# Expert inputs by scatter into fixed regions: routing, row movement and weight splitting rearranged in a decoder layer

## The edit

- A DRAM table gets a fixed region of 1,024 rows for each of the 16 experts. A row is 272 values: the token's 256 and 16 more, which hold where the result row goes for each expert. In the projection phase 17 DMAs on ScalarE's queue fill the whole table with empty rows; the staging of the first queries waits for them, since the fill's source is the query tile.
- A token's slot is its expert's region plus its count among earlier tokens, so it needs no block starts. Pool sends each tile's rows with four indirect DMAs, 32 in all, tiles 0 to 5 first. The one-hot inversion goes.
- Blocks are read with plain DMAs by SyncE, which loads each block's address from a register value. Three small VectorE operations per block (`target_rows`) pick the result rows out of the 16 extra values.
- Logits of tiles 0 to 5 move to the end of the attention phase; routing is done for tiles 0 to 5 and then for 6 and 7.
- The shared weights and those of experts 0 to 9, 11, 13 and 15 are split on VectorE; Pool splits those of 10, 12 and 14 during the blocks.
- TensorE loads the weight address of the next block behind the first product of this one.

```diff
-NBC = NB + NB % 2
+RW = D + E
+NO_ROW = 2.0 * TOPK * T
...
+        fill = Q[0][:, 0:RW]
...
             sp.wait_ge(s_rot, 2 * NPAIR)
+            sp.wait_ge(com.s_fill, 16 * E + 16)
             stage_q(sp, QR, Q[0][:].rearrange("p (a n) -> p a n", a=2), 0, s_qk[0])
...
+            nc.gpsimd.memset(fill[:, 0:D], 0.0)
+            nc.gpsimd.memset(fill[:, D:RW], NO_ROW).then_inc(com.s_empty, 1)
...
+            def no_rows(e):
+                act.wait_ge(com.s_empty, 1)
+                nc.scalar.dma_start(table[e * T:(e + 1) * T, :].rearrange("(p n) w -> p n w", p=P),
+                                    bc(fill, 1, T // P)).then_inc(com.s_fill, 16)
+
             for c in range(2, NW):
                 if c < NW - 1:
                     act.wait_ge(s_proj, 4 * (c - 1))
                 high_half(c)
+                if c == NW - 1:
+                    nc.scalar.dma_start(table[E * T:E * T + P, :], fill).then_inc(com.s_fill, 16)
+                for e in (range(2 * c - 4, 2 * c - 2) if c < 8 else range(c + 4, c + 5)):
+                    no_rows(e)
...
-            for g, tiles in enumerate(com.groups):
-                sp.wait_ge(f_xn, tiles.stop)
-                sp.dma_start(tab[tiles.start * P:tiles.stop * P, :].rearrange("(t p) d -> p t d", p=P), XN3[g]
-                             ).then_inc(com.s_tab, 16)
...
-                for m, (hi, lo) in enumerate((com.up_at, com.dn_at)):
-                    if at(i, r, N_SHARED + 2 + m):
-                        pool.wait_ge(f_shi, m + 1)
-                        nc.gpsimd.tensor_tensor(com.W[:, lo], com.shared_raw[m][:], as_f32(com.W[:, hi]), ALU.subtract)
-                for e in range(EARLY):
-                    if at(i, r, N_EXPERT + 2 + e):
-                        expert_low(nc.gpsimd, pool, com, e, com.s_wlo)
...
+                    if at(i, r, N_LOGITS[g] + 1 - g):
+                        act.wait_ge(f_logits, g + 1)
+                        nc.scalar.activation(com.ex[:, tiles.start:tiles.stop, :].rearrange("p t e -> p (t e)"),
+                                             ps_y[:, tiles.start * E:tiles.stop * E], ACT.Exp, scale=-1.0
+                                             ).then_inc(f_exp, 1)
...
+                for m, (hi, lo) in enumerate((com.up_at, com.dn_at)):
+                    if at(i, r, N_SHARED + 4 + 2 * m):
+                        dve.wait_ge(f_shi, m + 1)
+                        nc.vector.tensor_tensor(com.W[:, lo], com.shared_raw[m][:], as_f32(com.W[:, hi]), ALU.subtract)
...
+                    if at(i, r, N_LOGITS[g]):
+                        if g == 0:
+                            pe.wait_ge(f_glo, 1)
+                            pe.wait_ge(s_res, NT)
+                        else:
+                            pe.wait_ge(f_exp, 1)
+                        pe.wait_ge(f_xlo, g + 1)
+                        for t in tiles:
+                            for kc in range(KC):
+                                last = split3(nc.tensor, ps_y[:, t * E:(t + 1) * E], com.xnT, com.gw,
+                                              (slice(None), kc, slice(t * P, (t + 1) * P)), (slice(None), kc),
+                                              kc == 0, kc == KC - 1)
+                        last.then_inc(f_logits, 1)
...
+            def rows_in(b):
+                if b >= 3:
+                    sp.wait_ge(b_xT, b - 2)
+                    sp.wait_ge(b_dst, b - 2)
+                e = min(b, E - 1)
+                at = nc.sync.value_load(owner_i[0:1, 1, b:b + 1], min_val=P * b,
+                                        max_val=T * e + P * min(b - e, T // P))
+                sp.dma_start(xg[:, b % 3, :], table[bass.ds(at, P), :]).then_inc(b_in[b % 3], 16)
+
+            for e in range(EARLY, DVE_LOW):
                 expert(e)
-            sp.wait_ge(s_xn, 2)
-            sp.dma_start(tab[last_tiles.start * P:T, :].rearrange("(t p) d -> p t d", p=P), xn[:]
-                         ).then_inc(com.s_tab, 16)
-            sp.wait_ge(com.s_tab, 48)
-            sp.wait_ge(s_inv, 1)
-            for e in range(8, 12):
-                expert(e)
+            sp.wait_ge(s_owner, 1)
+            sp.wait_ge(s_sent, 16 * TOPK * NT)
+            for b in range(3):
+                rows_in(b)
             sp.wait_ge(f_down, NT)
-            for e in range(12, E):
-                expert(e)
+            for b in range(3, NB):
+                if b - 3 + DVE_LOW < E:
+                    expert(b - 3 + DVE_LOW)
+                rows_in(b)
...
             norm_power(nc, pool, last_tiles, len(com.groups), mhalf, nt, com.s_var, com.s_pow)
-            nc.gpsimd.memset(hs[:, :, SH:NSC * P], 0.0)
-            nc.gpsimd.memset(hb[:, :, INTER:2 * P], 0.0)
             nc.gpsimd.memset(sel[:, NT, :], 0.0)
             nc.gpsimd.memset(ones[:], 1.0)
+            nc.gpsimd.memset(start[:, E:E + 1], float(2 * P * NB))
             for c in cum:
-                last = nc.gpsimd.memset(c[:, :, 0:8], 0.0)
-            last.then_inc(s_zero, 1)
-            for e in range(EARLY, POOL_LOW):
-                expert_low(nc.gpsimd, pool, com, e, com.s_wlo)
-            pool.wait_ge(s_const, 32)
-            pool.wait_ge(s_lane, 1)
-            for t in range(NT // 2, NT):
+                nc.gpsimd.memset(c[:, :, 0:8], 0.0)
+            nc.gpsimd.memset(hs[:, :, SH:NSC * P], 0.0)
+            nc.gpsimd.memset(hb[:, :, INTER:2 * P], 0.0).then_inc(s_zero, 1)
+
+            def send(t):
                 for r in range(TOPK):
-                    j = t * TOPK + r
-                    last = nc.gpsimd.tensor_scalar(com.onehot[:, t, r, :], iota, lane[:, j:j + 1], None, ALU.is_equal)
-                last.then_inc(s_lane_hot, 1)
-
-            def rows_in(b):
-                if b >= 3:
-                    pool.wait_ge(b_xT, b - 2)
-                nc.gpsimd.indirect_dma_start(
-                    out=xg[:, b % 3, :], out_offset=None, in_=tab,
-                    in_offset=bass.IndirectOffsetOnAxis(ap=src_i[:, 1, b:b + 1], axis=0)).then_inc(b_in[b % 3], 16)
+                    nc.gpsimd.indirect_dma_start(
+                        out=table, out_offset=bass.IndirectOffsetOnAxis(ap=place_i[:, t, r:r + 1], axis=0),
+                        in_=com.xrow[:, t, :], in_offset=None, bounds_check=E * T - 1, oob_is_err=False
+                    ).then_inc(s_sent, 16)
 
             def rows_out(b):
+                pool.wait_ge(b_dst, b + 1)
                 pool.wait_ge(b_y, b + 1)
                 nc.gpsimd.indirect_dma_start(
                     out=rows, out_offset=bass.IndirectOffsetOnAxis(ap=dst_i[:, b:b + 1], axis=0),
                     in_=yb[:, b % 3, :], in_offset=None, bounds_check=TOPK * T - 1, oob_is_err=False
                 ).then_inc(b_out[b % 3], 16)
 
-            pool.wait_ge(com.s_tab, 48)
-            pool.wait_ge(s_src, 1)
-            for b in range(3):
-                rows_in(b)
-            pool.wait_ge(s_dst, 1)
-            for n in range(NB + 4):
-                if n + 3 < NB:
-                    rows_in(n + 3)
-                if n >= 4:
-                    rows_out(n - 4)
+            pool.wait_ge(com.s_fill, 16 * E + 16)
+            pool.wait_ge(s_place, 1)
+            for t in range(NT - 2):
+                send(t)
+            pool.wait_ge(s_place, 2)
+            for t in last_tiles:
+                send(t)
+            for b in range(NB):
+                rows_out(b)
+                if b in POOL_LATE:
+                    expert_low(nc.gpsimd, pool, com, POOL_LATE[b], s_even)
...
+            def ranking(ts, part):
+                n = ts.stop - ts.start
+                body = slice(8, 8 + E)
+                dve.wait_ge(s_sel, part + 1)
+                then(nc.vector.tensor_copy(cum[0][:, ts, body], sel[:, ts, :]))
+                for i, s in enumerate((1, 2, 4, 8)):
+                    x, y = cum[i % 2], cum[(i + 1) % 2]
+                    then(nc.vector.tensor_tensor(y[:, ts, body], x[:, ts, body], x[:, ts, 8 - s:8 + E - s], ALU.add))
+                then(nc.vector.tensor_tensor(rank[:, ts, :], cum[0][:, ts, body], sel[:, ts, :], ALU.mult))
+                nc.vector.scalar_tensor_tensor(com.xrow[:, ts, D:RW], rank[:, ts, :], float(T),
+                                               bc(token[:, ts], 2, E), ALU.mult, ALU.add)
+                then(nc.vector.tensor_tensor(oh[:, ts], bc(rank[:, ts, :], 2, TOPK), bc(bc(ranks, 1, n), 3, E),
+                                             ALU.is_equal))
+
+            def placing(ts, part):
+                n = ts.stop - ts.start
+                dve.wait_ge(s_counts, part + 1)
+                then(nc.vector.tensor_tensor(base[:, ts, :], counts[:, ts, :], bc(region, 1, n), ALU.add))
+                then(nc.vector.tensor_tensor(tmp[:, ts], oh[:, ts], bc(base[:, ts, :], 2, TOPK), ALU.mult))
+                then(nc.vector.tensor_reduce(place[:, ts, :], tmp[:, ts], AX.X, ALU.add))
+                nc.vector.tensor_copy(place_i[:, ts, :], place[:, ts, :]).then_inc(s_place, 1)
...
```

(234 more changed lines are left out.)

209 lines of the change are left out of this document (97 added, 112 removed).

## What the kernel has to compute

```python
scores = sigmoid(xf @ gate_w.T) + expert_bias          # 1024 tokens, 16 experts
gidx = top_k(scores.reshape(T, 4, 4).max(-1), 2)       # two of four groups
idx = top_k(masked_to_groups(scores), 4)               # four experts per token
w = take(sigmoid_scores, idx); w = w / w.sum(-1)
y = sum_e w[t, e] * ((silu(xf @ w1[e]) * (xf @ w3[e])) @ w2[e])
z = (silu(xf @ sw1) * (xf @ sw3)) @ sw2                # shared expert, every token
x = x + y + z
```

## Where the time went without the edit

| | us |
|---|---|
| median of three runs (lowest, highest) | 504.91 (503.58, 505.26) |
| the profiled execution: its own time | 506.48 |
| its span in the trace | 504.4 |
| TensorE busy | 409.8 (81%) |
| VectorE (DVE) busy | 351.3 (70%) |
| Pool busy | 242.6 (48%) |
| ScalarE (ACT) busy | 197.9 (39%) |

### One profiled run, no edit

How to read it: one execution, slowest core, us unless ns; L and a number is a source line. 1 busy time by engine, 2 the same in 40 slices (tenths; PEclk the granted TensorE clock), 3 DMA queues, 4 the chain that set the end, 5 groups by cost and what they waited for, 6 DMA issues and landing times. The chain is left out here.

```text
span 504.4 us, 8538 instructions
## 1 busy us (share of the span) xinstructions
PE 409.8 (81%) x2537; PEld 360.1 (71%) x2537; DVE 351.3 (70%) x768; ACT 197.9 (39%) x465; POOL 242.6 (48%) x228
## 2 busy tenths in 40 slices
PE   1999996799999999999962796665887998899920
PEld 0788885689989889888851696654776887787810
DVE  6899996477788889879768527983875444443437
ACT  1211212334546455556473133310674444444410
POOL 4199993123323222223228402442588777777620
PEclk9999997999999999999976578888799999999975
DMA  4333204455424425100090340006522333323257
GB/s 135 125 127 87 58 26 104 100 134 129 111 63 110 104 52 111 45 0 12 4 324 1 94 173 1 0 0 261 220 68 91 97 95 101 73 75 85 67 178 238
DMA packets 39715, 48.92 MB, mean 97 GB/s; under 512 B 22172, under 2 KB 30751, under 8 KB 39424
## 3 DMA queue, kind: packets, MB, share of 16 engines
q1 hardware_dynamic: 35168, 38.10, 26.2%
q0 software_dynamic: 4512, 10.37, 7.2%
HBM read 29.57 MB, written 8.26 MB: 75 GB/s over the span
## 5 line engine op out<-in xcount | busy, mean ns | idle before, releaser
L722 POOL TENSOR_TENSOR probabilities<-probabilities,row_inv 128x512 f32<-128x512 f32 x32 | 33.4, 1044 | 113.2 <-DVE row_inv L869 113.2
L1222 POOL DMA_INDIRECT rows_in<-token_rows,row_source x47 | 49.9, 1061 | 33.9 <-issue 12.5
L1228 POOL DMA_INDIRECT expert_rows<-rows_out,row_target x47 | 50.2, 1067 | 16.7 <-issue 13.7
L750 ACT ACTIVATE probabilities<-probabilities 128x512 f32<-128x512 f32 x32 | 20.2, 631 | 64.2 <-DVE probabilities L861 64.2
L124 PE MATMUL ps_first<-experts,rows_T_hi 128*128 (+1 forms) x94 | 35.8, 381 | 11.3 <-issue 8.2
L124 PE MATMUL ps_y<-wo_hi,out_T_hi 128*128 128x256 f32 x128 | 40.3, 314 | 0.0
L125 PE MATMUL ps_y<-wo_lo,out_T_hi 128*128 128x256 f32 x128 | 36.0, 282 | 0.0
L126 PE MATMUL ps_y<-wo_hi,out_T_lo 128*128 128x256 f32 x128 | 36.0, 281 | 0.0
L965 PE MATMUL ps_outT<-probs_T,v_blocks 128*128 128x256 f32 x128 | 34.5, 393 | 1.3 <-DVE out_T_lo L839 1.3
L943 PEld LDWEIGHTS ps_scores<-k_blocks,q_tile 128*128 128x128 f32 x256 | 34.3, 195 | 1.6 <-issue 0.2
L1444 DVE TENSOR_TENSOR gated<-ps_first,silu 128x176 f32<-128x176 f32 x47 | 16.0, 340 | 27.1 <-ACT silu L1281 27.1
(11 more groups left out here) (249 smaller groups left out, 1276.4 us busy)
## 6 DMA issues: line engine op xcount, KB each, us to landing
expert_raw<-in_experts SPq DMA_DIRECT2D x16, 608.0 KB, 8.1
q_tile<-q_rotated SPq DMA_DIRECT2D x64, 128.0 KB, 2.4
ranked_rows<-expert_rows SPq DMA_DIRECT2D x4, 1024.0 KB, 6.8
w_raw<-in_wqk SPq DMA_DIRECT2D x10, 256.0 KB, 2.9
v<-in_wo SPq DMA_DIRECT2D x2, 1024.0 KB, 5.2
k_blocks<-k_rotated SPq DMA_DIRECT2D x64, 32.0 KB, 1.9
v_blocks<-v SPq DMA_DIRECT2D x32, 64.0 KB, 2.2
x<-in_x SPq DMA_DIRECT2D x4, 256.0 KB, 3.5
```

The lines of the kernel that those rows point to most:

```text
L722: nc.gpsimd.tensor_tensor(e, e, bc(ri[:, q % 4, :], 2, SEQ), ALU.mult).then_inc(s_norm, 1)
L750: nc.scalar.activation(EX[:, r % 4, :, :], EX[:, r % 4, :, :], ACT.Exp, scale=SCALE).then_inc(s_exp, 1)
L1222: nc.gpsimd.indirect_dma_start(out=xg[:, b % 3, :], out_offset=None, in_=tab, in_offset=bass.IndirectOffsetOnAxis(ap=src_i[:, 1, b:b + 1], ...
L1228: nc.gpsimd.indirect_dma_start(out=rows, out_offset=bass.IndirectOffsetOnAxis(ap=dst_i[:, b:b + 1], axis=0), in_=yb[:, b % 3, :], in_offse ...
```

## Timing with the edit

Slower: a run takes 0.86% more time than it did.

The changed kernel takes 509.13 us (median of 12 runs, 507.19 to 513.60), the kernel before 504.54 us (503.58 to 506.87) on the same chip. The ratio is 1.0086 (95% interval 1.0062 to 1.0111): slower by 0.9%, outside the forecast range of 477 to 505 us and on the other side. The profiled execution took 509.09 us, its span is 507.3 us.

A forecast was written before the change was run, and what follows sets the result against it. The prediction took the path through attention's end, 32 scatters on Pool, then TensorE itself in the blocks. Its sum was 505 - 15 - 5 + 2 + 4 = 491, shaded to 490 us for a shorter tail, range 477 to 505 us.

The forecast's parts named there:

- The fill was charged 4 us: Projections: 17 DMAs write 18.0 MB, needing 45 to 60 us beside existing traffic while query staging waits; 4 us added.
- The end of attention: Attention's end: taking the splits off Pool, so VectorE no longer waits, removes about 7 us, although six tiles' logits move there.
- Blocks from 345 us, 15 us sooner: Attention to expert blocks: 32 Pool scatters replace one-hot products and gathers; blocks start 15 us sooner, attention's 7 us included.
- 5 us less in the blocks by moving the address load: The 47 blocks: moving TensorE's weight address load may hide half of its 0.27 us idle per block, 5 us less.
- The 2 us charged for VectorE's work: Expert blocks: VectorE's added work gives 2 us back.
- The way to the other side: Fill: row-sized writes well below 297 GB/s start attention 25 us late, giving 511 us; slower overall had chance 0.13.

## Looking back

### Why the prediction was wrong

The forecast was 490 us, the measured time 509.13 us. The main cause is the fill of the scatter table: its 18.0 MB run beside the projections and delay the first attention by 10.9 us. With 2.9 MB filled in its place the kernel took 497.97 us, 11.2 us less. The second is the place of the late weight splits in the block loop: with those of experts 10 to 15 all on VectorE behind blocks 4 to 9 it took 501.03 us, 8.1 us less. With both it took 489.29 us. In the terms of the forecast's sum, the fill cost 6.9 us more than charged, the gain up to the first block was 6.3 us in place of 15, and the blocks gained 0.2 us in place of 3: together 18.4 us, and the miss is 19.1 us. So the fill is the largest cost that was measured, and the gain up to the first block is the largest error in the sum.

- **The fill was charged 4 us and cost 10.9 us.** The forecast priced how long the writes take, 45 to 60 us, against the wait that staging of the queries has for them. That length was about right: from the first issue at 23.15 us to the last landing at 86.58 us it is 63 us, with full engines that moved 355 GB/s from 24 to 80 us. The cost comes in elsewhere. While the DMA engines were full, SyncE took 10.92 and 13.57 us to issue two groups of eight key stagings (5.37 and 5.17 us before), and ScalarE waited 7.01 us behind two of its own fills. SyncE's weight loads stand behind the key stagings in its program, so they were issued late (the last of the query and key weights at 64.75 us, before 53.57 us) and landed in 6.3 us (2.9 us before). VectorE, which splits the weights and makes the rotation products of the queries, waited 10.2 us for ScalarE's casts, and TensorE was busy 47.43 of 56 us from 24 to 80 us, before 51.79 us. The wait for the fill was not what ended last: staging started 0.03 us after Pool's last rotation. With a sixth of the writes the long issues, the slow loads and the delay all went; no run tells the share of the held issue from that of the slower loads.
- **The end of attention: right.** It was put at 7 us less, once Pool's splits are gone. From staging to the expert phase the kernel took 199.70 us, before 205.88 us: 6.2 us less. The norm of two tiles took 0.73 us in place of 5.55 us.
- **Blocks from 345 us, 15 us sooner: wrong by a misread row.** The forecast took the product at 360.13 us for the first block's. It is the third's; the first began at 353.89 us, so the same terms promised 8.9 us and not 15. The stage from the start of the expert phase to the first block was 68.96 us before, and the estimate of the new one (17 us to the first position, 43 us of scatters, 7 us for landing, load and transposes) was a stage of 67 us. It came out at 68.81 us. The terms held: 17.2 us to the first scatter at 306.92 us, 45.4 us for 32 of them, 6.2 us from there to the first product. What was wrong is the gain: 32 scatters in a row on one engine cost what the one-hot products and gathers had cost, and 0.2 us of saving is left. The last scatters were waited for: VectorE was idle for 11.58 us ahead of the first block's rows, and TensorE was busy 5.16 of the last 20 us (340 to 360 us).
- **5 us less in the blocks by moving the address load: seen in the later blocks, lost in the first 16.** From block 16 on (blocks are numbered from 0) a block takes 2.392 us, before 2.608 us, 6.5 us less over 30 blocks. (The forecast's 2.55 us per block counts from the misread row too; from the first block to the last it was 2.69 us.) TensorE's gaps ahead of a block's first product add up to 7.3 us there before and to none after, which fits the moved load. Pool's halved load fell in the same stretch, and no run parts the two. The 2 us charged for VectorE's work didn't foresee what happened: the first 16 blocks took 51.69 us, before 45.40 us. Two things were overlooked. The splits of experts 14 and 15 end 0.24 and 0.30 us ahead of the blocks that wait for them, so TensorE was idle for 2.68 and 3.05 us, and behind these idle times its granted clock was 0.71 from 400 to 420 us, part of which ran at the lower of its two levels (1.2 GHz). With no such wait, in the kernel with all late splits on VectorE, it was 1.00 from 365 to 401 us. With the same splits only moved up on the same engines, the first 16 blocks took 44.73 us. And Pool's three splits hold up VectorE's new small operations, 0.17 us alone, up to 3.22 us beside a split, behind which TensorE waited 1.89 us; with Pool's splits gone the first 16 blocks took 40.91 us.
- **The way to the other side was named, by a wrong mechanism.** The forecast said that attention could start 25 us late, if row-sized writes ran well below 297 GB/s. They didn't; attention started 10.9 us late with the engines full at 355 GB/s. That the time still came out near the 511 us named for that case is luck.

The slowing of VectorE by Pool is also told by the Trainium skill, in "SBUF — State Buffer", section "Who interferes with whom": a VectorE instruction with two SBUF inputs contends with a GpSimd instruction that reads SBUF, one with at most one SBUF input and outside the 2-port modes doesn't. The trace agrees. During Pool's split from 386.03 to 388.87 us, VectorE's timeline in the changed kernel has these rows:

```profile
386.11 0.43 DVE L1491 TENSOR_TENSOR gated_T_lo<-ps_gated_T,gated_T_hi 128x256 fp32r<-128x256 f32 x1
386.66 0.42 DVE L1498 TENSOR_TENSOR rows_T_lo<-ps_routing,rows_T_hi 128x256 fp32r<-128x256 f32 x1
387.00 1.91 DVE L1503 TENSOR_TENSOR b_target_hot<-rows_in,b_owner_hot 128x16 f32<-128x16 f32 x1
388.94 0.17 DVE L1504 TENSOR_REDUCE b_target<-b_target_hot 128x1 f32<-128x16 f32 x1
```

The first two read one operand from PSUM and keep their length. The third reads both from SBUF and ends at 388.91 us, 0.04 us after Pool's split.

### What to carry to other kernels

Price a bulk write by what it holds up on the engines that issue beside it, not only by when it ends: 15 MB less traffic, in a stretch where compute had set the pace before, gave 11.2 us. When work is moved to another engine, check for each consumer how many blocks ahead its input is done; here two splits that ended 0.3 us ahead of the waiting block left TensorE idle for 2.68 and 3.05 us, at a granted clock of 0.71 in place of 1.00 behind them. And before a stage's gain is claimed, take its first and last row from the trace by count, not by a line that also fits a later repetition.

### What the runs showed of the hardware beyond that

The DMA engines, full with row-sized writes of 1,088 bytes, moved 355 GB/s over 24 to 80 us with the other traffic, with a DMA share of 1.06: 335 GB/s for a full share, by the division that gave 297 GB/s for the block loop's rows. A queue that is not the one being filled is held too: the fill is on ScalarE's queue, and SyncE's issue of eight transfers of 32 KB went from 5.37 to 10.92 us. And of Pool's 32 scatters, 0.97 us each as a rule, seven took 1.31 to 1.83 us; five of these overlapped with a weight split on VectorE.
